# An attention and mixture-of-experts layer: bucket-sorting logits from one folded weight table, and the banks behind the scores emptied early by VectorE

**Profile.** The page is one execution under the profiler, slowest core; times in us unless marked ns, Lnnn a source line. Parts: engine busy times, 40 slices in busy tenths (PEclk is TensorE's granted clock), DMA queues, the critical chain, the costliest instruction groups (busy, mean ns, idle before and its releaser), DMA issues.

```text
span 1076.2 us, 32922 instructions
## 1 busy us (share of the span) xinstructions
PE 901.2 (84%) x11827; PEld 781.9 (73%) x11828; DVE 676.5 (63%) x2000; ACT 577.2 (54%) x1286; POOL 327.9 (30%) x282
## 2 busy tenths in 40 slices
PE   4889999999899999998998999856968887887750
PEld 3668878778788787786787877846868776886750
DVE  6673864955847649559467485475766665655626
ACT  3566665666566666665666665423535544454430
POOL 2320202202202112022022020200017777777771
PEclk8899999999999999999999999977989999899995
DMA  9400000000000000000000000204002322233238
GB/s 292 141 2 3 2 6 5 0 5 4 1 5 0 5 5 0 5 5 0 5 0 5 5 3 6 94 10 116 2 12 37 41 40 40 35 41 41 40 38 236
DMA packets 52994, 35.84 MB, mean 33 GB/s; under 512 B 8836, under 2 KB 48832, under 8 KB 52816
## 3 DMA queue, kind: packets, MB, share of 16 engines
q1 hardware_dynamic: 38304, 23.89, 7.4%
q0 software_dynamic: 12800, 9.83, 6.8%
q10 hardware_dynamic: 1840, 1.44, 0.5%
HBM read 21.69 MB, written 13.46 MB: 33 GB/s over the span
## 4 chain that ended last, share of the span: by engine, by line
PE 52%; DVE 24%; issue 11%; DMA 6%; DVEq 4%; ACT 2%; SPq 1%; POOL 0%; POOLq 0%
PE bank L1521 7%; PE bank L1590 6%; PE bank L1599 5%; PE bank L1553 5%; PE bank L1574 4%; DMA ffn_sum<-Pe,scatter_at 4%; PE bank L1483 4%; PE bank L1450 3%; PE bank L1493 3%; DVE Mt L651 3%; DVE Sc L655 2%; DVEq L976 2%; PE bank L1883 2%; PE bank L1894 2%; PE bank L1430 2%
## 5 line engine op out<-in xcount | busy, mean ns | idle before, releaser
L1116 ACT COPY mixed_kv<-bank 128x512 f32<-128x512 f32 x288 | 202.8, 769 | 114.1 <-PE bank L1509 50.5
L478 POOL TENSOR_TENSOR Pe<-smask,Sc 128x512 f32<-128x512 f32 x92 | 107.1, 1196 | 374.7 <-DVE Sc L682 374.7
L1450 PE MATMUL bank<-split 128*128 128x256 f32 x768 | 112.8, 293 | 26.9 <-ACT mixed_kv L1116 10.8
L524 POOL DMA_INDIRECT ffn_sum<-Pe,scatter_at x72 | 119.2, 1656 | 34.8 <-issue 14.5
L1450 PEld LDWEIGHTS bank<-split 128*128 128x128 f32 x768 | 97.1, 191 | 43.1 <-DVE Rx L624 15.5
L708 DVE TENSOR_TENSOR x<-bank,gates 128x256 f32<-128x256 f32 x16 | 6.8, 425 | 188.2 <-PE bank L1599 188.2
L1337 ACT ACTIVATE mixed_kv<-bank,biasT 128x128 f32<-128x128 f32 x288 | 82.5, 369 | 53.2 <-PE bank L1883 53.0
L655 DVE TENSOR_REDUCE Sc<-Mt 128x32 f32<-128x512 f32 x96 | 99.6, 1080 | 0.0
L514 POOL DMA_INDIRECT Pe<-ffn_rows,gather_at x72 | 72.5, 1006 | 87.0 <-DVE gather_at L985 65.4
L1521 PE MATMUL bank<-w_all,mixed_kv 128*64 128x64 f32 x1536 | 92.3, 222 | 0.0
L1518 PE MATMUL bank<-w_all,hT 128*64 128x512 f32 (+1 forms) x256 | 90.1, 487 | 0.0
(11 more groups left out here) (255 smaller groups left out, 1875.6 us busy)
## 6 DMA issues: line engine op xcount, KB each, us to landing
ffn_sum<-Pe SPq DMA_DIRECT2D x2, 2112.0 KB, 18.2
gates<-gate_rows SPq DMA_DIRECT2D x1, 2048.0 KB, 9.6
ffn_rows<-h_row SPq DMA_DIRECT2D x16, 128.0 KB, 1.9
w<-in_L_ffn_W_dram SPq DMA_DIRECT2D x1, 2048.0 KB, 8.1
h2T<-ffn_sum SPq DMA_DIRECT2D x4, 512.0 KB, 5.9
w<-ffn_sum SPq DMA_DIRECT2D x4, 512.0 KB, 6.0
out_dram<-x SPq DMA_DIRECT2D x4, 512.0 KB, 3.2
x<-in_L_attn_x_dram SPq DMA_DIRECT2D x2, 768.0 KB, 9.3
```

Source lines behind the costliest of these rows:

```text
L478: nc.gpsimd.tensor_tensor(*spread_of(j), ALU.mult).then_inc(p_ready, 1)
L524: nc.gpsimd.indirect_dma_start(sums_d[k % 2], bass.IndirectOffsetOnAxis(ap=scatter_at[:, k:k + 1], axis=0), y[k], None, compute_op=ALU.add ...
L1116: a.copy(out, in_).then_inc(act_evac, 1)
L1450: last = t_.matmul(out, lhsT=w_[:, col:col + P], rhs=of_tokens(h_), start=(k == 0), stop=(k == len(parts) - 1))
```

**Old kernel.**

| what | value |
|---|---|
| median of 3 runs | 1079.39 us (1075.55 to 1079.74) |
| the profiled execution, its span | 1077.95 us, 1076.2 us |
| TensorE (PE) busy | 901.2 us, 84% |
| VectorE (DVE) busy | 676.5 us, 63% |
| ScalarE (ACT) busy | 577.2 us, 54% |
| GpSimd (POOL) busy | 327.9 us, 30% |
| from 300 to 400 us: PE, DVE, ACT busy | 94.17, 58.39, 63.00 us |
| granted clock from 300 to 400 us | 1.00 |
| start of the local scores (L1550) in two slots that follow each other | 314.52 and 357.22 us |

**Task.**

```python
h = layernorm(x) * (1 + ca) + sa
q, k, v = heads of h @ w_q, h @ w_kv                  # 16 heads, 64 features
bq, bk, bv = sorted heads of q, k, v in buckets       # 12 heads, 64 buckets of 4 tokens
feats = concatenate([bq.sum(2), bk.sum(2)], axis=-1)  # 64 buckets x 128 features a head
R = softmax(relu(einsum('bud,bdv->buv', feats, sort_w)))   # 64 x 64 a head
bk_r = einsum('buv,bvtd->butd', R, bk)                # mixed keys, and values likewise
bk2 = concatenate([bk_r, bk], axis=2)
attn2 = softmax(einsum('buie,buje->buij', bq, bk2) * dh ** -0.5)
sink_out = einsum('buij,buje->buie', attn2, bv2)
out = concatenate([local_out, sink_out]) @ w_out + b_out
x = x + ga * out
x = x + gb * moe(layernorm(x) * (1 + cb) + sb)        # top-k choice over all tokens
```

**Modification.** The bucket sums' features are linear in the sums, so the two products are put together: in the prologue the query and key weights are turned, multiplied by `sortw` head by head, and kept in `folded` (128 rows, two halves of 384 columns). In each slot two matmuls, `hsum` against the two halves, make the logits. The features, their two ScalarE copies and their two bank uses are gone. The bucket tokens are turned together with the sorting matrix, in the free half of its second bank, and leave with the same copy. VectorE empties the logits' bank right behind the start of the softmaxes, and the first query bank between the two softmaxes; the other query banks follow in a new order. On TensorE queries 2 stand ahead of the first turned probabilities and queries 3 ahead of the second. The gate's logits move behind the output projection. The core of the diff:

```diff
--- before.py
+++ after.py
@@ -55,16 +55,13 @@
 
 
 
-A_FIRST = ["xT", "feat0", "feat1", "hb", "RT0", "RT1"]
+A_FIRST = ["xT", "RT0", "RT1"]
 
 
 def a_uses(prep, sort):
 
     order = ["xT"] * sort
-    order += [f"mix{k}" for k in range(4)] * prep
-    order += ["feat0", "feat1"] * sort
-    order += [f"mix{k}" for k in (4, 5)] * prep
-    order += ["hb"] * sort
+    order += [f"mix{k}" for k in range(6)] * prep
     order += ([f"K2{k}" for k in range(6)] + ["KL"] + [f"V2{k}" for k in range(6)] + ["VL0", "VL1"]) * prep
...
-        sortw = sb("sortw", [P, SH, NU])
+        folded = sb("folded", [P, 2, SP_ * NU])
...
         feats = sb("feats", [P, SH * NU])
+        sortw = feats[:, :].rearrange("p (k j v) -> p k j v", k=2, j=SP_)
         Rx = sb("Rx", [P, SP_, NU])
         Rd = sb("Rd", [P, SP_, 2, NU])
         r_max = sb("r_max", [P, SP_])
         r_sum = sb("r_sum", [P, SP_])
         r_inv = sb("r_inv", [P, SP_])
         RT = sb("RT", [P, SP_, 2, 2, NU])
-        sorts = RT[:].rearrange("p h s t u -> p (h s t u)")[:, 0:SH * NU]
+        turned_R = RT[:].rearrange("p h s t u -> p (h s t u)")
+        sorts, hb = turned_R[:, 0:SH * NU], turned_R[:, SH * NU:SH * NU + TPB * D]
         mixed_kv = sb("mixed_kv", [P, 3, SH * NT])
         hm = mixed_kv[:, 0, :].rearrange("p (h n) -> p h n", h=SH)
+        w_turned = mixed_kv[:, 0, 0:SH * P]
...
-            def r_start(n, use, bk):
+            def r_positive(use, bk):
 
                 dve.wait_ge(vec_full, use + 1)
                 v.tensor_scalar(Rx[:].rearrange("p h v -> p (h v)"), bk[:, 0:SP_ * NU], 0.0, None,
                                 ALU.max).then_inc(vec_evac, 1)
+
+            def r_start(n, use):
+
                 dve.wait_ge(vec_evac, use + 1)
                 v.tensor_reduce(r_max[:, :], Rx[:], AX, ALU.max).then_inc(r_step, 1)
                 dve.wait_ge(r_step, 3 * n + 1)
...
-            def soft_finish(b):
+            def soft_finish(b, meanwhile):
...
+                meanwhile()
...
                     soft_start(b, v_base(b) + vu["S1"] + 1)
-                    soft_finish(b)
+                    if sort:
+                        r_positive(*use("R"))
+                    soft_finish(b, lambda: queries_out(0, *use("Q0")) if prep else None)
...
                     first_norm([2, 3], 2 * LN1)
+                    r_positive(*use("R"))
+                if prep:
+                    for k in range(1 if att else 0, 2):
+                        queries_out(k, *use(f"Q{k}"))
                 if sort:
-                    r_start(m, *use("R"))
+                    r_start(m, use("R")[0])
                 if prep:
-                    for k in range(HP // 2):
+                    for k in range(2, HP // 2):
                         queries_out(k, *use(f"Q{k}"))
                 if sort:
...
-            act.dma_start(sortw[:, :, :], sortw_d.rearrange("o h f v -> f (o h) v")).then_inc(sortw_ld, 16)
+            for k in range(2):
+                for s in range(2):
+                    act.dma_start(sortw[s * DH:(s + 1) * DH, k, :, :],
+                                  sortw_d.rearrange("o (j s) f v -> s f (o j) v", s=2)[s, k * DH:(k + 1) * DH, :, :]
+                                  ).then_inc(sortw_ld, 16)
...
+            for i in range(3):
+                act.wait_ge(wqk_full, i + 1)
+                a.copy(w_turned[:, i * 4 * P:(i + 1) * 4 * P], bank[(1, 2, 4)[i]][:, :]).then_inc(wqk_set, 1)
...
-            def features(use):
-                for name, out, width in (("feat0", feats[:, 0:512], 512), ("feat1", feats[:, 512:SH * NU], SH * NU - 512)):
-                    u, bk = use(name)
-                    evac(u, bk, out, bk[:, 0:width])
-
-            def buckets_out(use):
-                u, bk = use("hb")
-                evac(u, bk, hb[:, :], bk[:, 0:TPB * D])
-
             def r_exponent(n):
                 act.wait_ge(r_sub, n + 1)
                 a.activation(Rx[:], Rx[:], ACT.Exp).then_inc(r_exp, 1)
@@ -1149,14 +1158,13 @@
                 evac(u, bk, KL[:, :, W:W + NT], bk[:, :].rearrange("p (h k) -> p h k", h=LP))
 
             def r_turned(use):
-                for i, (h0, h1) in enumerate(((0, 4), (4, SP_))):
+                for i in range(2):
                     u, bk = use(f"RT{i}")
-                    act.wait_ge(act_full, u + 1)
-                    a.copy(sorts[:, h0 * P:h1 * P], bk[:, 0:(h1 - h0) * P]).then_inc(act_evac, 1)
-
-            def mixed(use, parts):
+                    evac(u, bk, turned_R[:, i * 512:(i + 1) * 512], bk[:, :])
+
+            def mixed(use):
...
             turn(0, *first("xT"))
+            act.wait_ge(fold_full, 2)
+            for s in range(2):
+                last = a.copy(folded[:, s, :], bank[(4, 7)[s]][:, 0:SP_ * NU])
+            last.then_inc(fold_set, 1)
             in_order(0, 1)
...
                     local_values(use)
-                if post:
-                    gate_logits(b - 1)
                 if sort:
                     in_order(m, a_base(b) + au["VL1"] + 1)
                     r_turned(use)
+                if post:
+                    gate_logits(b - 1)
 
...
+            pe.wait_ge(w_ld, 32)
+            for i in range(2 * SP_):
+                k, j = i // SP_, i % SP_
+                col = k * HD + (LH + 2 * j) * DH
+                last = t_.transpose(bank[(1, 2, 4)[i // 4]][:, (i % 4) * P:(i % 4 + 1) * P], w_all[:, col:col + P], ident[:, :])
+                if i % 4 == 3:
+                    last.then_inc(wqk_full, 1)
...
-            def buckets(use, turned):
-
-                pe.wait_ge(act_evac, turned)
-                o = open_a(*use("hb"))
-                for T in range(TPB):
-                    last = t_.transpose(o[:, T * P:(T + 1) * P], hTt[:, 2 * T:2 * T + 2, :].rearrange("p t u -> p (t u)"),
-                                        ident[:, :])
-                last.then_inc(act_full, 1)
-
-            def features(n, use):
+            def sorting(n, use, bk):
 
                 pe.wait_ge(hsum_ready, n + 1)
-                for j in range(SH):
-                    if j % 8 == 0:
-                        o = open_a(*use(f"feat{j // 8}"))
-                    h = LH + j
-                    for s in range(2):
-                        last = t_.matmul(o[s * DH:(s + 1) * DH, (j % 8) * NU:(j % 8 + 1) * NU],
-                                         lhsT=w_all[:, s * HD + h * DH:s * HD + (h + 1) * DH], rhs=hsum[:, :],
-                                         start=True, stop=True)
-                    if j % 8 == 7 or j == SH - 1:
-                        last.then_inc(act_full, 1)
-
-            def sorting(featured, use, bk):
-
-                pe.wait_ge(act_evac, featured)
                 o = open_v(use, bk)
-                for j in range(SH):
-                    last = t_.matmul(o[(j % 2) * NU:(j % 2 + 1) * NU, (j // 2) * NU:(j // 2 + 1) * NU],
-                                     lhsT=feats[:, j * NU:(j + 1) * NU], rhs=sortw[:, j, :], start=True, stop=True)
+                for s in range(2):
+                    last = t_.matmul(o[s * NU:(s + 1) * NU, 0:SP_ * NU], lhsT=hsum[:, :], rhs=folded[:, s, :],
+                                     start=True, stop=True)
                 last.then_inc(vec_full, 1)
...
-            def r_turn(n, use):
+            def r_turn(n, use, token_turned):
+                pe.wait_ge(act_evac, token_turned)
                 pe.wait_ge(r_ready, n + 1)
                 for i, (h0, h1) in enumerate(((0, 4), (4, SP_))):
                     o = open_a(*use(f"RT{i}"))
                     for h in range(h0, h1):
                         last = t_.transpose(o[:, (h - h0) * P:(h - h0 + 1) * P], Rd[:, h, :, :].rearrange("p s v -> p (s v)"),
                                             ident[:, :])
...
+                    if h1 == SP_:
+                        for T in range(TPB):
+                            last = t_.transpose(o[:, (2 + T) * P:(3 + T) * P],
+                                                hTt[:, 2 * T:2 * T + 2, :].rearrange("p t u -> p (t u)"), ident[:, :])
                     last.then_inc(act_full, 1)
...
-            pe.wait_ge(w_ld, 32)
-            features(0, first)
-            buckets(first, 1)
-            pe.wait_ge(sortw_ld, 16)
-            sorting(3, 0, vbank[0])
+            pe.wait_ge(wqk_set, 3)
+            pe.wait_ge(sortw_ld, 64)
+            for j in range(SP_):
+                for k in range(2):
+                    for s in range(2):
+                        rows, i = slice(s * DH, (s + 1) * DH), k * SP_ + j
+                        last = t_.matmul(bank[(4, 7)[s]][:, j * NU:(j + 1) * NU], lhsT=w_turned[rows, i * P:(i + 1) * P],
+                                         rhs=sortw[rows, k, j, :], start=(k == 0), stop=(k == 1))
+                        if j == SP_ - 1 and k == 1:
+                            last.then_inc(fold_full, 1)
+            pe.wait_ge(fold_set, 1)
+            sorting(0, 0, vbank[0])
...
                 for w in range(PAIRS):
```

(54 more changed lines are left out.)

**After the run.** Run time went up by 2.2%.

The changed kernel takes 1103.87 us (median, 1100.13 to 1106.82) beside 1079.57 us of the kernel before, timed again with it: a ratio of 1.0221, 95% interval 1.0167 to 1.0275. It is 24 us slower, where 25 us faster was forecast. The profiled execution's span is 1103.0 us (1076.2 before). All the work is there that the change promises: PE executes 10799 matmuls instead of 11827, ACT is busy 564.5 instead of 577.2 us, and yet PE's busy time rises from 901.2 to 907.4 us. The profile shows each product of the features, of `sortw` and of the table as two matmuls, so the 48 and 24 that went are 24 and 12 products of the program, and the two products with the table stand as x4.

The account below looks back on a forecast made before the run. TensorE paces the slot, except a middle stretch paced by VectorE; 1.8 us saved in each of fourteen full slots gives 25 us, prologue and first slot about cancelling: 1079.4 - 25 = 1054 us, range 1045 to 1065.

Parts of the forecast that it names:

- VectorE paces the middle of the slot: From the first large score tiles to the local probabilities, VectorE runs almost without a gap and TensorE fills in around it.
- the removed features alone give little: Features ran while VectorE set the pace; dropping their 48 matmuls (1.62 us per slot) gains little without the early emptying.
- The size of TensorE's saving: Per slot, 1.62 us of features and 0.87 us of sorting go, about 0.6 us is added: about 1.9 us less.
- VectorE's side: Rx (0.54 us) and one query copy (0.69 us) go ahead; local probabilities end near 333.3 instead of 332.04.
- the spread heads' tiles: Spread heads' turned probabilities on TensorE start near 335.2 instead of 337.03, behind about 1.9 us of remaining work.
- the 1.8 forecast: Each full slot gets 1.8 us shorter by the spread heads' earlier start; fourteen full slots give 25 us.
- That TensorE stays at full speed: TensorE's clock in the full slots: the prediction does not mention it falling and gives no size.
- The way to the other side that was named: Query work stays behind the probabilities, only VectorE's added 1.2 us per slot remains: 17 us, 1096 us; slower given 0.04.
- The prologue, taken as paid back by the first slot: Turning weights and making the table in the prologue costs about the 2.72 us of features the first slot saves.

**Why the prediction was wrong.**

**The cause of the measured time.** The change made the kernel 24 us slower because VectorE now delivers the sorting logits for their exponential 1.3 us later in the slot (21.2 us behind the local scores, 19.9 before), and ScalarE, which works in a fixed order, has that exponential ahead of its copies of the first turned probability tiles. In the slot whose local scores start at 283.85 us ScalarE stood 4.53 us before it, and TensorE 1.85 us for the first copy, with a wait of 1.24 us shortly ahead; between 302 and 306 us TensorE was busy 1.94 us. That took back the whole gain of the early emptying, and behind it, in every second slot, TensorE ran 6.8 us at 1.2 GHz, which made that slot 3.0 us longer. With the exponential moved behind the first two copies, on ScalarE alone, the kernel took 1059.3 us instead of 1103.9. With only the 1.85 us wait filled by matmuls that nothing reads, it took 1084.6 us, 19.3 us less by the medians and 17.4 less with each kernel held against the one before as timed beside it: 17 to 19 of the 24 us were the half clock. The sum by the profiled executions is 3.5 us until the first local scores and 24.7 us in the slots, of which about 21 are the seven long slots' 3.0 us; the part behind the last local scores was 1.3 us shorter.

**That VectorE paces the middle of the slot and the removed features alone give little: right.** With the early emptying undone and the folded table kept, two slots took 85.5 us against 85.4 before, and the kernel 1081.3 us. The freed time turned into a wait for VectorE's first pass over the logits, 32.3 us from 100 to 650 us against 8.3 before. The balance hides two small terms: a slot at full clock took 42.3 us, 0.4 less than before, and every second one had a stretch at half clock and took 43.2. The features' 48 matmuls, put back with nothing reading them, cost a full slot next to nothing (41.19 against 41.16 us with the exponential moved).

**The size of TensorE's saving, forecast at 1.9 us a slot: right within 0.2.** The two products of 384 columns, four matmuls in the profile, show 0.81 us and not 0.6, so 1.62 + 0.87 - 0.81 = 1.7 us.

**VectorE's side: right.** The local probabilities were to end 18.8 us behind the local scores (333.3 against 314.5). They ended at 302.66 in the slot that starts at 283.85: 18.8 us. The second query copy was to end 19.5 us behind the local scores and did at 19.4. The second turned tile was done at 304.73, 20.9 us behind them; the forecast had it at 20.7.

**That the spread heads' tiles, the third turned tile and those after it, then start at once, 20.7 us behind the local scores: wrong, and this is the step that failed.** They started at 22.7. The forecast went from VectorE's rows to TensorE's and left out the engine between them. Turned tiles alternate between two banks, so the third needs ScalarE's copy of the first. In the kernel before that copy was held up little: the exponential ended at 334.95, 0.3 us behind the first turned tile, and TensorE had no wait ahead of the spread heads. But ScalarE already stood 1.76 us before that exponential, waiting for VectorE's subtraction (from 332.67 to 334.43 us), and the diff gave the rest: VectorE now has two query copies ahead of the logits' subtraction, and ScalarE's order of exponential, local keys and tiles was not touched. VectorE's subtraction ended 19.9 us behind the local scores before (its row from 333.13, for 1.27 us) and 21.2 us after, while the tile it now held up was ready at 19.6. With the exponential moved behind the first two copies, the spread heads started at 20.7 us, the forecast figure, and slots took 41.16 us: 1.5 us less than before, of the 1.8 forecast.

**That TensorE stays at full speed: not stated, and wrong.** The granted clock in the slots was 1.00 before, and the sum priced all TensorE work by it. A wait that the forecast did not see was followed by 6.8 us at 1.2 GHz. The Trainium skill, "TensorE: Matmul & The Clock Gate", section "Why this matters for your kernels", advises against idle gaps between bursts of matmuls, since the clock falls behind them. The trace agrees in kind: the half clock went when this gap was filled and nothing else was changed. The gap here, 1.85 us, is shorter than those that the page warns of, so in size the measurement goes beyond it. The removed features put back elsewhere in the slot did not bring the full clock back (1106.8 us).

**The way to the other side that was named: the wrong one.** It had the queries fail to move ahead of the probabilities and only VectorE's 1.2 us a slot stay, 1096 us. The queries did move (queries 2 ran ahead of the first turned tile), and those 1.2 us show as a wait of 1.24 us ahead of the first tile, which the kernel with the exponential moved, at 1059.3 us, has as well.

**The prologue, taken as paid back by the first slot: a miss of 3.5 us.** The fold waited for `sortw` until 15.9 us and then took 5.38 us, so the first logits were taken up 4.2 us later. How much of that is left at the first local scores differs among the kernels with the table (58.4 to 63.7 us in the profiled executions), and goes with how long TensorE's slow stretch lasts there: the first mix products take 2.08 us in the late ones and 1.50 to 1.60 us in the early ones. Each figure is from one execution, and kernels that do the same work up to that point lie on both sides, so how much of the 3.5 us the fold costs each time stays open.

**What to carry to other kernels.**

When a change moves work forward between two engines, write down the order of every engine that stands between them, also of one that is half idle: an in-order engine with one instruction whose input became later holds back all behind it, and here one such exponential was worth 45 us of 1104. The Trainium skill says the same of the queues in "PSUM — Partial Sum Buffer", section "Engine vs sequencer instructions": ScalarE's and VectorE's queues are strictly first in, first out; the 4.53 us before the exponential, with a finished tile waiting behind it, are that rule in this trace. Work taken from an engine in a stretch where another engine sets the pace becomes waiting, and a new wait on TensorE has to be priced by what the clock does behind it and not by its length alone.

**What the runs showed of the hardware.**

A wait of 1.85 us, with 1.24 us of waiting shortly ahead of it, was followed by 6.8 us at 1.2 GHz in every second slot and none in the others, from the second slot on, in a loop whose slots do the same work: 45.8 and 42.8 us in turn. The slot without the fall has the same wait, 1.84 us. Filled, it left all slots at 42.8 us. With the early emptying undone there was a single wait of 2.5 us with denser work around it: TensorE was busy 5.5 of the 8 us that end with that wait, and 4.9 of 8 in the changed kernel. It came with much less, about 3.5 us at half clock in every second slot, and slots of 43.2 and 42.3 us. So the length of the longest wait does not tell the cost. Why the clock falls in every second slot and not in every one stays open.

TensorE's busy time is no measure of its work where the clock moves. The changed kernel has 1028 matmuls fewer than the kernel before and 6.2 us more busy time.
